# One P V product per batch for the four tail keys, added by VectorE, and their sums in four 32-column tiles

### What is the reference?

```python
k = jnp.concatenate([pm, k], axis=2)          # 4 persistent keys + 256 keys = 260
v = jnp.concatenate([pm, v], axis=2)
scores = jnp.einsum('bhid,bhjd->bhij', q, k) * scale
causal = j <= i + (kv_len - n)
scores = jnp.where(causal, scores, jnp.finfo(scores.dtype).min)
attn = jax.nn.softmax(scores, axis=-1)
out = jnp.einsum('bhij,bhjd->bhid', attn, v)
out = out.transpose(0, 2, 1, 3).reshape(b, n, heads * dim_head)
x = x + out @ w_out.T
```

### What was edited?

The tail product leaves the single attends. The attend of pair 7 ends with one product for each of the two heads of a pair index, over all pairs at once: the 32 tail rows (8 pairs by 4 keys) against 32 columns (8 pairs by 4 queries), the V rows now laid out 128 wide, into 32 spare columns of the same PSUM bank. VectorE scales the 32 columns and adds them to the last 4 queries of each pair in the copied output (end_add); the division waits for this add, and so does the first attend of the next batch. The buffer of tail probabilities is doubled, and the load of tail V moves to one place per batch. In the sums, two 128-column matmuls become four with 32 columns each.

```diff
--- before.py
+++ after.py
@@ -115,7 +115,7 @@
 
         qk_h = sb("qk_h", [P, NPAIR, 2 * NKEY], f16)
         v_sb = sb("v_sb", [P, 2, DI], f32)
-        v_end = sb("v_end", [P, DI], f32)
+        v_end = sb("v_end", [P, P], f32)
 
         top = sb("top", [P, 2, QT, P], f32)
         masked = sb("masked", [P, 2, SW0 + NKEY], bf16)
@@ -123,7 +123,7 @@
 
 
 
-        prob_end = sb("prob_end", [P, 2, NPAIR, NEND], f32)
+        prob_end = sb("prob_end", [P, 2, 2, NPAIR, NEND], f32)
         prob_end_sum = sb("prob_end_sum", [P, 2, NEND], f32)
         raw = sb("raw", [P, 2, NPAIR, NT], f32)
         linv = sb("linv", [P, NT], f32)
@@ -160,14 +160,14 @@
             "h_stats h_rstd h_xn h_tr h_hi_done h_lo_done "
             "qk_proj qk_read swapped0 swapped1 rope_sum hi_done sm_ready max_done top_tr top_copied "
             "st_ready exp_done causal_done pv_ready raw_done sum_ready linv_done linv_stored spread0 spread1 norm_done y_ready x1_done "
-            "v_ready v_done v_end0 v_end1 sx_done sx_rstd xn_ready xt_ready xt_hi_done xt_lo_done gate_ready gate_read state_done "
-            "end_exp end_summed k_end_done cf_ready cf_done fin_sum fin_sum_pool fin_tanh fin_out fin_out_pool stored "
+            "v_ready v_done v_end sx_done sx_rstd xn_ready xt_ready xt_hi_done xt_lo_done gate_ready gate_read state_done "
+            "end_exp end_summed end_added k_end_done cf_ready cf_done fin_sum fin_sum_pool fin_tanh fin_out fin_out_pool stored "
             "dve_tick pool_tick dve_pro dve_s dve_h dve_b dve_c pool_h pool_b").split()}
 
         POOL_H = 2
         swapped = [S["swapped0"], S["swapped1"]]
         spread = [S[f"spread{i}"] for i in range(2)]
-        v_pm, v_ended = [S["v_pm0"], S["v_pm1"]], [S["v_end0"], S["v_end1"]]
+        v_pm = [S["v_pm0"], S["v_pm1"]]
         FIN, FIN_DVE_ADD, FIN_DVE_RES = 8, 6, 5
         FIN_ORDER = (0, 1, 6, 2, 3, 7, 4, 5)
         XCH = (0, 1, 4, NB // 2, NB)
@@ -267,15 +267,18 @@
                 sp.wait_ge(S["v_done"], 4 * bj + 2 * half + 1)
                 sp.sem_inc(S["sp_tick"], 1)
                 sp.dma_start(v_sb[0:NPM, 0, col:col + DI // 2], pm_v[:, col:col + DI // 2]).then_inc(v_pm[half], 16)
-                wait(sp, S["pv_ready"], NPAIR * (bj - 1) + 4 * half + 4)
+
+            def tail_values(bj):
+
+                wait(sp, S["pv_ready"], NPAIR * bj)
                 sp.sem_inc(S["sp_tick"], 1)
-                if isinstance(bj, int) and bj == 0 and half == 0:
+                if bj == 0:
                     sp.wait_ge(S["ve_stored"], 16)
                     sp.wait_ge(S["casts_pool"], 11)
-                rows = slice(NEND * bj, NEND * bj + NEND) if isinstance(bj, int) else bass.ds(bj * NEND, NEND)
-                sp.dma_start(v_end[32 * half:32 * half + KE, col:col + DI // 2],
-                             v_end_dram[rows, col:col + DI // 2].unsqueeze(0).to_broadcast([4, NEND, DI // 2])
-                             ).then_inc(v_ended[half], 16)
+                for half in range(2):
+                    src = v_end_dram[NEND * bj:NEND * bj + NEND, half * DI // 2:(half + 1) * DI // 2]
+                    sp.dma_start(v_end[32 * half:32 * half + KE, :],
+                                 src.rearrange("k (s n) -> s k n", s=NPAIR // 2)).then_inc(S["v_end"], 16)
 
             def body(j, p):
                 a, b, c = real(j), real(j - 1), real(j - 2)
@@ -291,6 +294,7 @@
                         sp.dma_start(v_end_dram, raw[:, 1, 0:4, :].rearrange("p c n -> p (c n)")).then_inc(S["ve_stored"], 16)
                     if b and s == 3:
                         tails(j - 1, 1)
+                        tail_values(j - 1)
                     if a and s == 6:
                         tails(j, 0)
 
@@ -316,7 +320,7 @@
             G.memset(eps[:, :], EPS_LN).then_inc(S["casts_pool"], 1)
             G.memset(one_e2[:, :], 1.0 + EPS_RMS).then_inc(S["casts_pool"], 1)
             G.memset(e1_e2[:, :], EPS_LN * EPS_RMS).then_inc(S["casts_pool"], 1)
-            G.memset(prob_end[:, :, :, :], 0.0).then_inc(S["casts_pool"], 1)
+            G.memset(prob_end[:, :, :, :, :], 0.0).then_inc(S["casts_pool"], 1)
             G.memset(prob_end_sum[:, :, :], 0.0).then_inc(S["casts_pool"], 1)
             G.memset(v_end[:, :], 0.0).then_inc(S["casts_pool"], 1)
 
@@ -463,10 +467,10 @@
                 if s % 4 == 0:
 
                     half = s // 4
-                    wait(act, S["pv_ready"], NPAIR * (bj - 1) + 4 * half + 4)
-                    wait(act, S["end_summed"], bj)
+                    wait(act, S["pv_ready"], NPAIR * (bj - 1))
+                    wait(act, S["end_summed"], bj - 1)
                     rows = slice(32 * half, 32 * half + KE)
-                    A.activation(prob_end[rows, :, s:s + 4, :].rearrange("p e s q -> p e (s q)"),
+                    A.activation(prob_end[rows, bj % 2, :, s:s + 4, :].rearrange("p e s q -> p e (s q)"),
                                  ps_st[rows, :, SCOL:SCOL + KE], ACT.Exp).then_inc(S["end_exp"], 1)
                 A.activation(prob[:, s % 4, :, :], ps_st[:, :, 0:SCOL], ACT.Exp).then_inc(S["exp_done"], 1)
 
@@ -668,8 +672,15 @@
 
                 dve.wait_ge(S["end_exp"], 2 * bj + 2)
                 wait(dve, S["sum_ready"], 4 * bj)
-                V.tensor_reduce(prob_end_sum[0:64, :, :], prob_end[0:64, :, :, :].rearrange("p e s q -> p e q s"), AX.X,
+                V.tensor_reduce(prob_end_sum[0:64, :, :], prob_end[0:64, bj % 2, :, :, :].rearrange("p e s q -> p e q s"), AX.X,
                                 ALU.add).then_inc(S["end_summed"], 1)
+
+            def end_add(cj, par):
+
+                dve.wait_ge(S["raw_done"], NPAIR * cj + NPAIR)
+                o = raw[:, par, :, QE:NT]
+                V.scalar_tensor_tensor(o, ps_pv[:, NT:NT + NPAIR * NEND].rearrange("p (s n) -> p s n", s=NPAIR), 1.0 / RS, o,
+                                       ALU.mult, ALU.add).then_inc(S["end_added"], 1)
 
             def invert(cj):
 
@@ -682,7 +693,7 @@
                 if n % 2 == 0:
                     dve.wait_ge(spread[n // 2], 32 * (cj + 1))
                 if n == 0:
-                    dve.wait_ge(S["raw_done"], NPAIR * cj + NPAIR)
+                    dve.wait_ge(S["end_added"], cj + 1)
                 o = raw[:, par, 2 * n:2 * n + 2, :]
                 V.tensor_tensor(o, rinv[:, 2 * n:2 * n + 2, :], o, ALU.mult).then_inc(S["norm_done"], 1)
 
@@ -760,6 +771,8 @@
                             scan_starts()
                     if a:
                         rotate(j, s)
+                    if s == 1 and c:
+                        end_add(j - 2, p)
                     if s == 0 and d:
                         xt_low(j - 3)
                     if s == 5 and n:
@@ -926,18 +939,20 @@
                 if s % 4 == 0:
                     half = s // 4
                     pe.wait_ge(S["v_done"], 4 * bj + 2 * half + 2)
-                    pe.wait_ge(v_ended[half], 16 * (bj + 1))
                     pe.wait_ge(v_pm[half], 16 * (bj + 1))
-                    pe.wait_ge(S["end_exp"], 2 * bj + half + 1)
+                if s == 0:
+                    wait(pe, S["end_added"], bj)
                 for kc, q0, c0 in CHUNKS:
                     for e in range(2):
                         col = (2 * s + e) * DH
-                        T.matmul(ps_pv[OWN[e], q0:NT], v_sb[:, kc, col:col + DH], prob[:, s % 4, e, c0:c0 + NT - q0],
-                                 start=(kc == 0), stop=False)
-                for e in range(2):
-                    col = (2 * s + e) * DH
-                    last = T.matmul(ps_pv[OWN[e], QE:NT], v_end[:, col:col + DH], prob_end[:, e, s, :],
-                                    start=False, stop=True)
+                        last = T.matmul(ps_pv[OWN[e], q0:NT], v_sb[:, kc, col:col + DH], prob[:, s % 4, e, c0:c0 + NT - q0],
+                                        start=(kc == 0), stop=(kc == 1))
+                if s == NPAIR - 1:
+                    pe.wait_ge(S["v_end"], 32 * (bj + 1))
+                    pe.wait_ge(S["end_exp"], 2 * bj + 2)
+                    for e in range(2):
+                        last = T.matmul(ps_pv[OWN[e], NT:NT + NPAIR * NEND], v_end[:, e * DH:e * DH + DH],
+                                        prob_end[:, bj % 2, e, :, :].rearrange("p s n -> p (s n)"), start=True, stop=True)
                 last.then_inc(S["pv_ready"], 1)
 
             def sums(bj, g):
@@ -954,9 +969,9 @@
                                         start=(g == 0 and kc == 0), stop=False, skip_group_check=True)
                 if g == 3:
                     pe.wait_ge(S["end_summed"], bj + 1)
-                    for e in range(2):
-                        last = T.matmul(ps_sum[:, QE:NT], ones_end[:, e, :], prob_end_sum[:, e, :],
-                                        start=False, stop=(e == 1), skip_group_check=True)
+                    for r in range(4):
+                        last = T.matmul(ps_sum[32 * r:32 * r + 32, QE:NT], ones_end[:, r % 2, 32 * r:32 * r + 32],
```

(1 more changed line is left out.)

### What did one profiled run look like?

How to read it: one execution, slowest core, us unless ns; L and a number is a source line. 1 busy time by engine, 2 the same in 40 slices (tenths; PEclk the granted TensorE clock), 3 DMA queues, 4 the chain that set the end, 5 groups by cost and what they waited for, 6 DMA issues and landing times.

```text
span 1246.4 us, 38015 instructions
## 1 busy us (share of the span) xinstructions
PE 1157.4 (93%) x13841; PEld 858.0 (69%) x13841; DVE 992.9 (80%) x3415; ACT 622.6 (50%) x1305; POOL 633.8 (51%) x948
## 2 busy tenths in 40 slices
PE   1799999999999999999999999999999999999940
PEld 0367777777777777777777777777777777777730
DVE  3777888888888888888888888888878888888436
ACT  2355554555555555555555555555555555555412
POOL 1464555555555545465555555555545555555205
PEclk9799999999999999999999999999999999999975
DMA  9223333332233333322333333223333332333114
GB/s 273 86 76 103 104 93 108 102 102 87 79 98 102 93 109 101 102 77 86 98 102 98 101 108 98 81 82 98 102 100 102 102 98 74 93 102 98 44 38 135
DMA packets 72554, 122.63 MB, mean 98 GB/s; under 512 B 12593, under 2 KB 27442, under 8 KB 72242
## 3 DMA queue, kind: packets, MB, share of 16 engines
q1 hardware_dynamic: 72082, 118.64, 31.6%
q10 hardware_dynamic: 288, 1.57, 0.3%
HBM read 44.14 MB, written 8.91 MB: 43 GB/s over the span
## 4 chain that ended last, share of the span: by engine, by line
PE 71%; DVE 15%; issue 4%; DMA 4%; SPq 2%; POOL 1%; ACT 1%; POOLq 0%; DVEq 0%; ACTq 0%
PE bank_pv L935 12%; PE bank L847 11%; PE bank_st L898 10%; PE bank_sum L969 8%; PE bank_sum L952 6%; PE bank L861 5%; PE bank_sm L875 5%; DVE masked L662 5%; DMA rope_c<-rope_b 3%; PE bank_st L901 2%; PE bank L998 2%; PE bank L1000 2%; PE bank_sum L958 1%; DVE c_lo L750 1%; PE bank_sm L883 1%
## 5 line engine op out<-in xcount | busy, mean ns | idle before, releaser
L353 POOL TENSOR_TENSOR qk<-rope_a,rope_c 128x512 f32<-128x512 f32 x256 | 333.3, 1302 | 276.9 <-DMA rope_c<-rope_b 269.7
L662 DVE CUSTOM_DVE_ANT_0 masked<-bank_sm,mask_q 128x132 bf16<-128x132 f32 (+1 forms) x1024 | 307.7, 356 | 40.3 <-PE bank_sm L875 39.8
L471 ACT ACTIVATE prob<-bank_st 128x776 f32<-128x776 f32 x256 | 208.6, 815 | 164.2 <-PE bank_st L901 163.4
L651 DVE TENSOR_TENSOR rope_a<-bank,cos 128x512 f32<-128x512 f32 x256 | 174.1, 680 | 113.7 <-PE bank L847 102.1
L344 POOL TENSOR_SCALAR_AFFINE_SELECT prob<-prob 128x256 f32<-128x256 f32 x256 | 116.8, 456 | 272.6 <-ACT prob L471 272.4
L898 PE MATMUL bank_st<-qk 64*128 64x256 f32 (+1 forms) x2048 | 239.5, 326 | 0.0
L935 PE MATMUL bank_pv<-prob,v_sb 128*64 128x256 f32 (+1 forms) x2048 | 224.7, 340 | 0.6 <-ACT raw L494 0.4
L456 ACT ACTIVATE qk_h<-qk 128x512 f16<-128x512 f32 x256 | 159.4, 623 | 98.5 <-POOL qk L353 98.4
L898 PEld LDWEIGHTS bank_st<-qk 64*128 64x128 f32 x2048 | 154.6, 187 | 31.6 <-issue 0.8
L652 DVE TENSOR_TENSOR rope_b<-bank,sin 128x512 f32<-128x512 f32 x256 | 173.7, 679 | 0.0
L935 PEld LDWEIGHTS bank_pv<-prob,v_sb 128*64 128x64 f32 x2048 | 124.4, 136 | 71.1 <-issue 30.6
(11 more groups left out here) (147 smaller groups left out, 1790.6 us busy)
## 6 DMA issues: line engine op xcount, KB each, us to landing
rope_c<-rope_b SPq DMA_DIRECT2D x512, 128.0 KB, 2.1
rinv<-linv_scratch SPq DMA_DIRECT2D x128, 256.0 KB, 4.6
linv_scratch<-linv SPq DMA_DIRECT2D x64, 64.0 KB, 2.1
out<-x_sb SPq DMA_DIRECT2D x8, 512.0 KB, 4.8
v_end<-v_end_scratch SPq DMA_DIRECT2D x64, 32.0 KB
pre<-w_qkv_t ACTq DMA_DIRECT2D x1, 1024.0 KB, 5.4
v_sb<-pm_v SPq DMA_DIRECT2D x64, 8.0 KB
pre<-w_qkv_t ACTq DMA_DIRECT2D x1, 512.0 KB, 6.5
```

The costliest lines, as they stand in the source:

```text
L353: G.tensor_tensor(qk[:, s, :].rearrange("p (u n) -> p u n", u=2)[:, :, 0:NT], rope_a[:, s % 4, :].rearrange("p (u n) -> p u n", u=2), rope ...
L471: A.activation(prob[:, s % 4, :, :], ps_st[:, :, 0:SCOL], ACT.Exp).then_inc(S["exp_done"], 1)
L651: V.tensor_tensor(rope_a[:, s % 4, :], ps_proj[:, :], cos[:, :], ALU.mult)
L662: ins = V.tensor_tensor_reduce(masked[:, e, c0:c0 + n], ps_sm[:, e, c0:c0 + n], mask_q[:, c0:c0 + n], 1.0, LOWEST, ALU.add, ALU.max, top[: ...
```

### What were the times without the change?

| what | value |
|---|---|
| median of 3 runs | 1249.54 us |
| the profiled execution's own time | 1248.09 us |
| its span | 1246.4 us |
| TensorE busy | 1157.4 us (93%) |
| VectorE busy | 992.9 us (80%) |
| ScalarE busy | 622.6 us (50%) |
| GpSimd busy | 633.8 us (51%) |
| granted TensorE clock, mean | 0.975 |
| tail P V matmuls (line 939), busy | 60.0 us, 1024 records |
| tail sum matmuls (line 958), busy | 19.5 us, 128 records |

### What happened to the run time?

The edit saved 1.6% of the run time.

The changed kernel takes 1229.04 us (median of 4 runs, 1227.8 to 1232.88) against 1249.68 us before (median of 4, 1247.98 to 1250.38): 20.6 us less, ratio 0.9841, 95% interval 0.9828 to 0.9854. The span of the profiled execution went from 1246.4 to 1226.3 us, 20.1 us less, and its mean granted clock is nearly the same (0.975 and 0.973).

A forecast was written before the change was run, and what follows sets the result against it. TensorE, 93% busy, was taken to set the pace except in one VectorE stretch per batch. Attends 0.65 us plus sums 0.27 us gave 0.92 us, times 32 batches 29 us, so 1220 us, 8 times in 10 between 1207 and 1236.

The forecast's parts named there:

- The bound of 1212 us: Forecast time if each of the five counted attends gained the full 0.17 us of its tail's issue time.
- The sums: Tail-key sums, 0.47 us for four full-array records: eight records on 32-column tiles take about 0.2 us, 0.27 us gained.
- The attends (P V of one pair of heads): Tail matmuls removed from eight attends, 0.17 us of issue time each: 0.13 us gained in each of five, 0.65 us.
- VectorE's stretch swallows the attends of steps 6 and 7: Attends of pairs 5 and 6 fall where VectorE's maxima, residual and normalisation hold the chain (608.76 to 615.61 us): no gain.
- The add and the two waits for it: One small VectorE add per batch, about 0.2 us, should fit the gap where VectorE idles waiting for TensorE.
- the way in which the time was to end at 1254 us: Add queued behind VectorE's other work, 1 us late or more per batch, delays TensorE's first attend and eats the gain.

### Why was the prediction right, and where its terms were off?

The forecast was 1220 us (1207 to 1236), 29 us less; measured were 1229.04 us, 20.6 us less. The direction and the range held. The gain per attend was put at about twice what was measured, that of the sums over a third too small, and losses of about 0.2 us per batch at waits for VectorE were missed in part. The two errors of size point opposite ways and partly cancel (0.65 + 0.27 us forecast; 0.33 us for five attends and 0.43 us for the sums measured), which was luck: that the time came out in the range speaks for neither of the two terms. The bound of 1212 us for a full 0.17 us per attend was also added up 2 us too low: 5 x 0.17 + 0.27 us make 1.12 us, 36 us in all, so 1214 us.

**The main cause of the measured gain is TensorE's shorter queue of small matmuls, above all in the sums of the tail keys (the sums of the exponentials, by which the softmax divides).** With the sums changed alone the kernel took 1236.72 us, 13.6 us less than before, and with the P V part changed alone 1242.34 us, 8.0 us less.

**The sums: forecast 0.27 us per batch, measured 0.43 us.** Four full-array records took 0.47 us (618.94 to 619.41 us in the trace of before), 0.12 us each. I priced the eight new ones at 0.2 us by the rate of the tail records on 64 columns. They cost far less: sums without a tail take 0.80 us to the next group (590.52 to 591.32 in the timeline after), and with the eight records 0.84 us. They use the same four column tiles as the sums before them and follow without a gap (0.68 us from the start of the sums to theirs).

Three things changed at once in these records: the weights went from 128 to 32 columns; records on different column tiles overlap; and each tile now gets only the head of the pair whose sums it holds, where a full-width matmul also fed zeros to the other tiles. No run takes them apart. The full-array records start 112 ns after each other in the trace of before, and the first of them takes 133 ns, so with half of them left out an estimated 0.24 us of the 0.47 would remain. The eight new ones cost 0.04 us, so the other 0.2 us came from the narrower weights and the tiles. The starts of single records show how. With the tail issued twice, records on the same 64-column tile follow each other in 59 ns once they are running, about half of the 112 ns at 128 columns, and a record on the other tile starts only 7 ns later. The eight records on 32-column tiles all start within 0.05 us, 7 or 8 ns apart. The Trainium skill, "TensorE: Matmul & The Clock Gate", section "LDWEIGHTS (loading the stationary operand)", has a load take columns / 1.2 ns, that is 107 ns for 128 columns and 53 ns for 64; by that rule, this trace agrees to within 6 ns (112 and 59 ns). By the same rule 32 columns take 27 ns, which no run here shows by itself, since the loads of the four tiles overlap and only two records follow each other on each tile.

**The attends (P V of one pair of heads): forecast 0.13 us gained in each of five, measured 0.07 us; this is the step that failed.** I took the 0.17 us from the start of the tail to the start of the next group and allowed 0.04 us for the changeover to full-array matmuls. Without the tail the group before it needs 0.81 us to the next group, where it needed 0.71 us to the tail, so 0.10 us of the 0.17 stays. Five attends at 0.13 us were to give 0.65 us; at 0.07 us they give 0.33 us. When the tail was issued twice, the four additional records did cost 0.11 us. What one saves by removing the only group of them is less than what one pays for adding another. The same page of the Trainium skill, section "Back-to-back issue gap", puts a matmul of 1 to 64 columns at about 60 cycles or 25 ns; for records on different column tiles this trace does not agree, and the measurement decides: they start 7 ns apart, and the eight records of the tail sums took 0.16 us up to the next group (610.37 to 610.53 us), 20 ns each with the changeover in it.

**VectorE's stretch swallows the attends of steps 6 and 7: right in the median batch, about half right over all.** The loop has eight steps per batch; in the last two TensorE runs up to a matmul that waits for VectorE's normalised rows. The prediction gave nothing for the two attends there. The median from the start of the last matmul before it to the start of the waiting one grew from 0.41 to 0.54 us, 0.13 us, just the two attends' 2 x 0.07 us. The mean grew by 0.06 us only (0.34 to 0.40), so over all batches about half of what these two attends gave came through. With a subtraction of VectorE taken out of that stretch the median fell to 0.11 us in both kernels, and the median step that holds it then shrank by 0.40 us instead of 0.27 us.

**What was not foreseen:** step 6, where the output projection waits for VectorE's division, grew by 0.08 us in the mean although its median fell by 0.06 us. In 9 batches after, against 4 before, it took over 5.75 us. In one of them VectorE had waited 1.39 us for the load of the rotation's swapped rows, and the division was late in turn (timeline after):

```profile
593.22 0.69 DVE L655 TENSOR_TENSOR rope_a<-bank,cos 128x512 f32<-128x512 f32 x1 [1.39 <-DMA rope_c<-rope_b]
597.01 1.29 DVE L698 TENSOR_TENSOR raw<-rinv,raw 128x512 f32<-128x512 f32 x2
597.75 2.05 PE L984 MATMUL bank_sum<-wo_sb,raw 128*128 128x128 f32 x16 [0.28 <-DVE raw L698]
```

In most of the others no such load was late; there VectorE had waited about 1.3 us for ScalarE's high half of the next batch's rows, where 0.83 us is most common:

```profile
982.56 0.48 DVE L608 SCALAR_TENSOR_TENSOR h_lo<-bank,nw,h_hi 128x256 f16<-128x256 f32 x1 [1.34 <-ACT h_hi L415]
```

The counts come from one trace of each kernel, and they scatter: the kernel before without the subtraction has 8 such batches, the changed kernel without the add 10, and the kernel before with the tail issued twice 1. Whether the change brings them is not settled.

**The add and the two waits for it: right.** The prediction put the add of about 0.2 us into a gap of VectorE; it took 0.18 us, and the next operation still waited 0.35 us for TensorE. Without the add and its waits the kernel took 1227.37 us, a ratio of 0.983 (0.9792 to 0.9869) to before, where the full change has 0.9841. So the way in which the time was to end at 1254 us, a late add holding up TensorE in every batch, did not happen. The clock had no part either, at 1.00 of full speed from 100 to 1100 us before and after.

Sum with measured terms: 0.43 for the sums and 7 x 0.065 for the attends, less 0.02 for the new product of pair 7, make 0.87 us; 0.06 us goes back at the wait for VectorE's normalised rows (the means, as in the rest of this sum) and about 0.14 us in the long steps 6 (from the median's 0.06 less to the mean's 0.08 more). That leaves 0.67 us, 21 us over 32 batches, beside the measured 20.6.

### What carries over to other kernels?

Price a small group of matmuls by the start-to-start length of the whole stage with and without a group like it, elsewhere in the same trace, not by the distance from its own start to the next start: here attends gave back 0.07 us of 0.17, and sums 0.43 of 0.47. Small matmuls are worth giving the tile shape of the group that they follow, and weights no wider than the output needs; the two were tried together here, not one by one. Where TensorE and VectorE take turns in leading, read TensorE's waits from starts as well; the idle column showed 1.0 us at the wait for the normalised rows in the whole steady loop before the change (100 to 1100 us), where taking the subtraction out of VectorE's stretch gave back 9.2 us by the times and 6.6 us by the spans of the profiled executions.

### What did the runs show of the hardware that was not expected?

Eight float32 records of four columns on 32-column tiles, behind sums on the same tiles, cost 0.04 us in all (0.84 against 0.80 us), while four full-array records of the same four columns cost 0.47 us. A 32-column product in place of the 4-column one on 64-column tiles cost 0.01 to 0.02 us more. And the first four tail records of an attend cost 0.07 us, but four more 0.11 us. Records on different column tiles start 7 ns apart; on the same tile they follow in 59 ns at 64 columns of weights, and full-array records in 112 ns.
